# Gated convolution attention of the last layer: the second pass starts right behind the last stacking, and the last chunk's first-pass products run between its steps

**Trace summary.** The page is one execution under the profiler, slowest core; times in us unless marked ns, Lnnn a source line. Parts: engine busy times, 40 slices in busy tenths (PEclk is TensorE's granted clock), DMA queues, the critical chain, the costliest instruction groups (busy, mean ns, idle before and its releaser), DMA issues. The chain is left out here.

```text
span 1031.8 us, 12948 instructions; the slowest of 8 cores (1020.4 to 1032.0 us)
## 1 busy us (share of the span) xinstructions
PE 917.0 (89%) x4806; PEld 589.5 (57%) x4806; DVE 675.8 (65%) x1334; ACT 408.7 (40%) x655; POOL 123.0 (12%) x113
## 2 busy tenths in 40 slices
PE   6799999999998789999937578759899999997997
PEld 3434444444444468888825467649777777662454
DVE  2778888888885685455576587656374134568675
ACT  3534444444441622232237254435322322222784
POOL 0000000000000110000013385414253000000000
PEclk9989999999999689999969798979999999997999
DMA  5000000000000000000061232140000000000000
GB/s 110 1 1 0 1 0 1 0 1 1 0 1 5 22 1 1 0 1 1 1 164 56 73 88 73 49 116 1 1 2 1 0 1 1 1 1 1 12 11 21
DMA packets 39006, 21.09 MB, mean 20 GB/s; under 512 B 3104, under 2 KB 38560, under 8 KB 38944
## 3 DMA queue, kind: packets, MB, share of 16 engines
q1 hardware_dynamic: 32940, 17.40, 6.5%
q10 hardware_dynamic: 6004, 2.87, 1.0%
HBM read 15.01 MB, written 5.24 MB: 20 GB/s over the span
## 5 line engine op out<-in xcount | busy, mean ns | idle before, releaser
L301 ACT ACTIVATE l_exps<-l_exps,l_neg_max 128x4096 f32<-128x4096 f32 x32 | 118.8, 3713 | 146.0 <-DVE l_neg_max L324 146.0
L319 DVE TENSOR_SCALAR_CACHE_REDUCE l_exps<-l_score 128x1024 f32<-128x1024 f32 x128 | 151.5, 1219 | 4.0 <-PE l_score L178 3.8
L194 PE MATMUL l_value<-l_exps,l_h_scaled 128*128 128x512 f32 x256 | 121.5, 618 | 3.1 <-issue 3.1
L194 PE MATMUL l_work<-l_exps,l_h_scaled 128*128 128x512 f32 x256 | 118.4, 604 | 0.0
L194 PEld LDWEIGHTS l_value<-l_exps,l_h_scaled 128*128 128x128 f32 x256 | 47.1, 194 | 62.0 <-issue 61.3
L194 PEld LDWEIGHTS l_work<-l_exps,l_h_scaled 128*128 128x128 f32 x256 | 46.0, 189 | 56.6 <-issue 56.6
L71 PE MATMUL l_work<-l_ahead_conv_high,l_ahead_w_low 128*128 128x512 f32 x144 | 67.0, 466 | 0.0
L71 PE MATMUL l_value<-l_exps_high,l_tok_low 128*128 128x512 f32 x128 | 53.3, 417 | 4.9 <-issue 3.9
L73 PE MATMUL l_work<-l_ahead_conv_high,l_ahead_w_high 128*128 128x512 f32 x144 | 57.7, 400 | 0.0
L72 PE MATMUL l_work<-l_ahead_conv_low,l_ahead_w_high 128*128 128x512 f32 x144 | 57.6, 400 | 0.0
L347 DVE TENSOR_TENSOR l_x_ch<-l_x_ch,l_work 128x512 f32<-128x512 f32 x60 | 41.1, 686 | 19.7 <-PE l_work L194 19.7
(11 more groups left out here) (276 smaller groups left out, 1868.2 us busy)
## 6 DMA issues: line engine op xcount, KB each, us to landing
l2a_v_tile<-l_v SPq DMA_DIRECT2D x76, 49.0 KB
l2a_v_tile<-l_v ACTq DMA_DIRECT2D x52, 49.0 KB
l_y<-whole_tok_b SPq DMA_DIRECT2D x8, 256.0 KB, 3.4
whole_tok_a<-l_y SPq DMA_DIRECT2D x4, 512.0 KB, 6.5
l_v<-l2a_n_tok SPq DMA_DIRECT2D x8, 256.0 KB, 2.6
l2b_w_stage<-in_l_w SPq DMA_DIRECT2D x1, 1152.0 KB, 8.0
whole_tok_a<-in_x SPq DMA_DIRECT2D x2, 512.0 KB, 7.9
out<-whole_tok_b SPq DMA_DIRECT2D x4, 256.0 KB, 2.3
```

Source lines behind the costliest of these rows:

```text
L194: mm = pe.matmul(value_ps[i % 4][:, :], h_scaled[:, slot, :], exps[:, slot, c * CHUNK:(c + 1) * CHUNK], start=(k == 0), stop=(k == GROUP - 1))
L301: act.activation(exps[:, slot, :], exps[:, slot, :], ACT.Exp, bias=neg_max[:, slot:slot + 1], accum_out=total[:, slot:slot + 1]).then_inc( ...
L319: dve.tensor_scalar(exps[:, slot, q * QUARTER:(q + 1) * QUARTER], score_ps[i % 2][:, :], 1.0, None, ALU.mult, ALU.max, accum_out=quarter_m ...
```

**Old kernel.**

| what | value |
|---|---|
| median of 3 runs (lowest to highest) | 1050.64 us (1028.39 to 1053.45) |
| the profiled execution: its own time, span of its slowest core | 1033.87 us, 1032.0 us |
| spans of the 8 cores | 1020.4 to 1032.0 us |
| granted TensorE clock, mean of each core | 0.940 to 0.948 |
| TensorE busy, share of the span | 917.0 us, 89% |
| VectorE busy | 675.8 us, 65% |
| ScalarE busy | 408.7 us, 40% |

**Task.**

```python
q = f @ Wq + bq                      # f = c3 reshaped to (B, N, 128)
k = f @ Wk + bk
v = f @ Wv + bv
dot = einsum("bnd,bmd->bnm", q, k) / 4
mask = tril(ones((N, N)), -1)        # position n sees the positions before it
dot = dot - (1 - mask) * 1e10
dot = dot - max(dot, axis=-1)
e = exp(dot) * mask
atten = einsum("bnm,bmd->bnd", e / (sum(e, axis=-1) + 1e-10), v)
out = x + c3 + tile(atten, 8) @ W3 + b3
```

**Modification.**

`late_first` deals the 16 products of the last chunk and the second "maxima" entry out over steps 3 to 27 of the second pass, two in every three steps. `score_uses` is the new common order in which first-pass and second-pass scores take the three banks. The "maxima" entry of tiles 0 to 11 moves into the list of chunk 6, which runs within and right behind the last convolution. TensorE no longer waits at the head of the second pass for every first-pass score and every v; a query group waits for the stacked chunks and the v that it reads. VectorE takes the maxima two steps behind the product.

```diff
--- before.py
+++ after.py
@@ -1572,6 +1572,7 @@
     LEAD = 6
     GROUPS = [(0, OWN - PER), (OWN - PER, OWN)]
     HEAD_TAPS = 4
+    LATE_FROM, LATE_STEPS, LATE_ENTRIES = 3, 3, 2
     PROJECT_TAP, VALUE_TAP = 3, 4
     with ExitStack() as ctx:
         mem = Memory(nc, ctx, "l3")
@@ -1652,8 +1653,9 @@
         FIRST, first_of = [], []
         for g in range(CHUNKS):
             entries = [(t, k) for t in range(OWN_PER * g, OWN_PER * (g + 1)) for k in range(key_chunks(t))]
+            if g == CHUNKS - 2:
+                entries.insert(2, ("maxima", 0))
             if g == CHUNKS - 1:
-                entries.insert(2, ("maxima", 0))
                 entries.append(("maxima", 1))
             first_of.append([len(FIRST) + e for e in range(len(entries))])
             FIRST += entries
@@ -1667,6 +1669,26 @@
             value_first[g + 1], gate_first[g + 2] = first_of[g][:cut], first_of[g][cut:]
         left_first = gate_first[CHUNKS]
+        late_first = {}
+        for k, i in enumerate(first_of[CHUNKS - 1]):
+            late_first.setdefault(LATE_FROM + LATE_STEPS * k // LATE_ENTRIES, []).append(i)
+        score_uses = [("first", i) for i in range(first_of[CHUNKS - 1][0])] + [("score", i) for i in range(LEAD)]
+        for i in range(len(SECOND)):
+            if i + LEAD < len(SECOND):
+                score_uses.append(("score", i + LEAD))
+            score_uses += [("first", j) for j in late_first.get(i, [])]
+        def score_bank(use):
+            return score_ps[score_uses.index(use) % 3]
+        def score_bank_free(pe, use):
+            u = score_uses.index(use)
+            if u >= 3:
+                before, j = score_uses[u - 3]
+                pe.wait_ge(first_used if before == "first" else exp_ready, j + 4)
+            return score_ps[u % 3]
         STACKS = ("q", "k")
         WIDTH = {"q": OWN_PER * P, "k": CHUNK}
@@ -1843,8 +1865,7 @@
             def first(i):
                 t, c = FIRST[i]
-                pe.wait_ge(first_used, i + 1)
-                ps = score_ps[i % 3]
+                ps = score_bank_free(pe, ("first", i))
                 if t == "maxima":
                     start, end = GROUPS[c]
@@ -1898,12 +1919,6 @@
             for k in (1, 2):
                 for i in share(left_first, k, 3):
                     first(i)
-            for i in first_of[CHUNKS - 1]:
-                first(i)
-            pe.wait_ge(first_used, len(FIRST) + 3)
-            pe.wait_ge(v_ready, CHUNKS)
             pe.wait_ge(w3_ready, 1)
@@ -1914,9 +1929,10 @@
                     k = starts_at.index(PER * c)
                     pe.wait_ge(max_stacked[k], 48)
-                pe.wait_ge(exp_ready, i + 1)
-                ps = score_ps[i % 3]
+                if m == 0:
+                    pe.wait_ge(stacked, 2 * c + 2)
+                ps = score_bank_free(pe, ("score", i))
                 skip = masked_tile(c, m) * P
                 diagonal = m >= KEYS_PER * c
                 mm = pe.matmul(ps[:, skip:CHUNK], k_stack[:, m * P:(m + 1) * P], q_stack[:, c * CHUNK + skip:(c + 1) * CHUNK],
@@ -1931,6 +1947,8 @@
                 if m == 0:
                     pe.wait_ge(sum_copied, c + 1)
+                    pe.wait_ge(v_ready, 2 * c + 2)
                 skip = masked_tile(c, m) * P
                 last = m == KEYS_PER * c + KEYS_PER - 1
                 if not split_step(i):
@@ -1968,6 +1986,8 @@
                 values(i)
                 if i + LEAD < len(SECOND):
                     scores(i + LEAD)
+                for j in late_first.get(i, []):
+                    first(j)
                 if i in MIX_AT:
                     mix(MIX_AT.index(i))
             mix(OWN_CHUNKS - 1)
@@ -2040,7 +2060,7 @@
                 elif i >= RING:
                     act.wait_ge(summed, i - RING + 1)
-                act.activation(full_exps(i), score_ps[i % 3][:, skip:CHUNK], ACT.Exp, scale=SCALE4).then_inc(exp_ready, 1)
+                act.activation(full_exps(i), score_bank(("score", i))[:, skip:CHUNK], ACT.Exp, scale=SCALE4).then_inc(exp_ready, 1)
                 if i > 0:
                     high_half(act, "act", i - 1)
             high_half(act, "act", len(SECOND) - 1)
@@ -2083,7 +2103,7 @@
             def maximum(i):
                 t, c = FIRST[i]
-                ps = score_ps[i % 3]
+                ps = score_bank(("first", i))
                 dve.wait_ge(first_made, i + 1)
                 if t != "maxima":
@@ -2184,8 +2204,6 @@
                 if k < 2:
                     subtract_parts(CHUNKS - 1, k)
             split_values(CHUNKS - 1)
-            for i in first_of[CHUNKS - 1]:
-                maximum(i)
             def take(c):
@@ -2221,6 +2239,8 @@
                 high_half(dve, "dve", i)
                 if i > 0:
                     low_half(dve, i - 1)
+                for j in late_first.get(i - 2, []):
+                    maximum(j)
                 if i in TAKE_AT:
                     take(TAKE_AT.index(i))
                 if i in OUTPUT_AT:
```

**Predicted.** VectorE was taken to set the pace ahead of the second pass, TensorE to bind the pass itself. 12.4 - 4.3 - 2 - 0.6 = 5.5 us faster, from 1033.87 and 1028.39 us to likeliest 1025 us, range 1018 to 1045 us.

**Outcome.** Run time went up by 2.9%.

| | before | after |
|---|---|---|
| median (lowest to highest), 4 runs each | 1040.08 us (1028.39 to 1053.45) | 1061.24 us (1058.26 to 1062.45) |
| ratio after / before | | 1.0294, 95% interval 1.0247 to 1.0342: slower |
| the profiled execution: own time, span | 1033.87 us, 1032.0 us | 1058.26 us, 1056.2 us |
| TensorE busy | 917.0 us, 89% | 938.1 us, 89% |
| VectorE busy | 675.8 us, 65% | 674.4 us, 64% |

The ratio compares 1058.26 and 1060.20 us with 1028.39 and 1029.51 us, and it can't be read as the price of the change alone. In those two executions of the changed kernel six and four of the eight cores had a mean granted clock of 0.91 to 0.92 in place of 0.93 to 0.95. In the profiled one the lowered clock lies in the second layer, which the change does not touch.

The account below looks back on a forecast made before the run.

Parts of the forecast that it names:

- The first exponential comes 12.4 us earlier: Head of the second pass: ScalarE's wait for VectorE's last reductions goes, so the first exponential follows the table load, 12.4 us earlier.
- 12.5 + 11.1 us of VectorE's work against 24.3 us of TensorE's; for the hand-over I take off 2 us: Second pass with late products: VectorE 23.6 us against TensorE 24.3 us, both nearly full; sharing three banks costs 2 us.
- The term of 2 us: Second pass: loss allowed for TensorE and VectorE, both nearly full, handing three shared banks to each other, 2 us.
- 18 products more on TensorE, 4.3 us: Second pass, bound by TensorE: sixteen late products plus the triangle products, about 18 x 0.24 us, add 4.3 us.
- One more product ahead of the last stacking, 0.6 us: Ahead of the last stacking: one more product costs VectorE 0.6 us.
- banks bind at every late product, 14 us, about 1035 us: Second pass: TensorE waits some 0.9 us for VectorE's reduction at each of 16, 14 us not 2; clock low through first steps.

**Why the prediction was wrong.**

The prediction was 1025 us, half a per cent faster, with a range of 1018 to 1045 us; 1061.24 us was measured. The main causes are two, and they add. The changed last attention costs 7.6 us per core (6.5 us from the last gate product to the end, 1.1 us ahead of it), because VectorE's late row maxima, queued two steps behind their products, keep it from running ahead with the splitting of exponentials and leave TensorE idle for 8.0 us of the 41.6 us in which they are threaded. The larger part of the measured difference, some 20 us, is a granted TensorE clock of 0.81 in the second layer on some pairs of cores, which comes with either kernel (24 of 72 cores each) and by chance stood only on the changed kernel's side of the ratio of 1.0294. Executions in which every core was seen without it took 1033.87 and 1035.06 us before and 1040.60 and 1041.23 us changed: inside the range, but on the other side of the forecast, and that sign is the attention's own doing.

In what follows the stretch is the time from the first exponential of the second pass to VectorE's second copy of sums, where all late products lie; it grew from 24.0 to 41.6 us.

- **"The first exponential comes 12.4 us earlier": right in size.** From the last gate to the first exponential a core took 23.6 us and now takes 11.4 us, 12.2 less. With the threading undone and the rest of the change kept it took 22.0 us, so the threading gives 10.6 us of it and the rest of the change 1.6 us.
- **"12.5 + 11.1 us of VectorE's work against 24.3 us of TensorE's; for the hand-over I take off 2 us": this is the step that failed.** The sum of work was not far off (26.7 us on VectorE). But two sums that fit side by side say nothing of order. VectorE takes its instructions one after another. Before, it had low halves of exponentials ready 0.1 to 3.8 us before TensorE read them, two of them in hand when it turned to its longest piece, the output of a query group, and TensorE never waited for one. With a reduction two steps behind each late product VectorE had to stand and wait for TensorE (12.3 us in all on one core), and then made TensorE wait for the halves behind it: 3.33 us behind the output of a query group, 2.38 us behind the splitting of the last maxima and a copy of sums (1.0 us of it within the stretch), 0.2 to 0.6 us at most other places. The term of 2 us was in truth 8.0 us of idle time, plus what the clock took. With the reductions four steps behind in place of two, and nothing else altered, the stretch fell from 41.6 to 32.3 us and its idle time to 2.8 us, and the last gate to the end took 95.9 us, 2.7 us less than the 98.6 us before the change. With the reductions at a sixteenth of their width, a kernel that leaves out most of those maxima and takes 7.5 us of work from VectorE, the stretch fell by only 3.1 us. The Trainium skill, TensorE: Matmul & The Clock Gate, section "Architectural detail: the array is 16× 32×32, not 1× 128×128", has VectorE's queue as strictly first in, first out; the trace agrees, since the halves were issued only behind the 2.1 us of output that stood ahead of them.
- **"18 products more on TensorE, 4.3 us": too small.** TensorE's busy time in the stretch rose by 9.6 us, from 24.0 to 33.6 us. With the maxima four steps behind it rose by 5.5 us, to 29.5 us, at a granted clock about as before (0.90 to 0.95) and for 17 more products on record: 0.32 us each, where the prediction had 0.24 us. In the changed kernel the stretch takes in two more late products and three more ordinary score products, and the clock makes the rest. So more than half of the growth of 17.6 us is time in which TensorE works, and of the 8.3 us that the stretch still has too much with the maxima four steps behind, 5.5 us are of this kind.
- **A fall of the clock within the stretch was not priced.** In the changed kernel's profiled execution the granted clock fell to the lower level, 1.2 GHz, on six cores around the end of the idle time of 3.33 us, and once more behind the idle time of 2.38 us; right behind the 3.33 us TensorE's 512-column score products took 0.65 us in place of 0.38 on one of them. On two cores it stayed up, with as much idle time. These had a mean of 0.93 in the stretch, which took 39.7 us, against 0.84 to 0.92 and 40.7 to 42.9 us, and from the last gate to the end they took 102.3 and 102.4 us, against 104.6 to 107.0 us. So of the 6.5 us some 2.8 us are these falls, an estimate from the two groups of cores. In the kernel before, with the maxima four steps behind, and with the output moved behind the late products, which took the 3.33 us down to 0.60 us, it stayed up on all eight cores once the first 7 us of the second pass were over.
- **"One more product ahead of the last stacking, 0.6 us": the size was 1.1 us, and a gain behind it was missed.** The moved maxima entry, the only part of the change that runs there, lengthened the last convolution chunk from 19.7 to 20.8 us on every core. With the threading undone and the rest of the change kept, the time from the last gate to the end fell from 98.6 to 96.6 us. So that rest is worth some 0.9 us, too little to show in the core spans.
- **The strongest way to the other side was "banks bind at every late product, 14 us, about 1035 us": near in size by luck, wrong in mechanism.** Cores that kept their clock through the second layer went from 1026.2 to 1034.7 us. But the waits were for low halves, not for banks, and they came to 8.0 us, with TensorE's longer busy time making up the rest. Banks became what TensorE's products wait for only with the maxima four steps behind (1.5 us on one core) and six steps behind (3.4 us).
- **The range was too narrow at the top.** The kernel before had itself been timed at 1050 and 1053 us, and the range stopped at 1045 us. With one to three pairs of cores at a mean clock of 0.91 to 0.92 the kernel before took 1050 to 1056 us, the changed one 1057 to 1062 us; a median of a few executions can fall on either side.

What stays open: why the granted clock fell within the stretch on six cores and not on two with the same idle time; and why a pair of cores gets the lower clock in the second layer in one execution and not in the next. The 8.5 us between the core spans of 1026.2 and 1034.7 us and the 7.6 us of the last attention differ by 0.9 us, which is small beside the scatter of single cores (1019.6 to 1032.7 us before, 1026.3 to 1043.9 us changed). The best order of the late work that was tried is worth little: with four steps the core spans were 1024.7 us against 1026.2 us before.

**What to carry to other kernels.**

Before threading work into a full stretch, ask of each engine not only whether the sums fit but how far it runs ahead of the one it feeds, and whether the new instruction waits for something that comes later than that: an instruction that waits for step i, queued at step i + 2, cuts the lead to two steps at most, and a long piece behind it becomes a wait. Place the consumer later, until the buffers bind (with three banks four steps cost less here than two or six), and keep long pieces out of that stretch. When a ratio is larger than the last stage can explain, read the spans and clocks of all cores first, and measure the change on the stage that it touches, from its first event to the end of each core.

**What the runs showed of the hardware.**

- In the second layer some cores were granted a clock of 0.81 from 390 to 510 us while TensorE was full (29.59 to 30.00 us busy in windows of 30), where other cores of the same execution had 1.00. Neighbouring 512-column products started 0.26 us apart there and 0.23 us apart on a core at 1.00. That is neither of the levels of 1.2 and 2.4 GHz. Cores of the kernel before with a mean clock of 0.912 to 0.920 took 22.8 us more than those at 0.93 or more (1049.0 against 1026.2 us). The Trainium skill, TensorE: Matmul & The Clock Gate, Part 1: The HAM clock gate, tells of a peak-current limiter that takes a whole die to 13/16 of the clock once three of its cores run dense matmuls. The size agrees with the 0.81; that a whole die is taken is not what was seen here: cores 0 and 1 were at 1.00 in 390 to 420 us while core 2 of the same die was at 0.81.
- It came in pairs of neighbouring cores (0 and 1, 2 and 3, 4 and 5, 6 and 7). In 34 executions of all these kernels 56 of 136 pairs had a mean clock below 0.93, and in none was one core of a pair below and the other not.
- Within the second pass TensorE's granted clock fell from 2.4 to 1.2 GHz around the end of an idle time of 3.33 us on 13 of 16 cores (two executions of the changed kernel), and behind one of 2.83 us on 8 of 8 (the narrow reductions); with the 3.33 us taken down to 0.60 us by moving the output it fell on none of 8. On the 13 cores the last attention took 104.6 to 107.0 us, on the other three 102.3 or 102.4 us.
- A reduction that VectorE makes of TensorE's product of step i cost 9.2 us less, from the last gate to the end, when it was queued at step i + 4 than at step i + 2 (95.9 against 105.1 us), with the same instructions.
